# The causal edge of the second scores' pass: an additive mask product on TensorE, or a clamp and a 0/1 multiply on GpSimd

## The diff under test

The mask product of the second pass is left out of `pe_scores`. The input `amask_t` (0 or -3e38) becomes `keep_t` (1 or 0), of the same shape and place. GpSimd, after its three memsets on a diagonal unit's P, clamps the four triangles at 3e38 and then, after a wait on its own semaphore `clamp`, multiplies them by `keep_t`; "clear" is signalled by the multiply instead of the last memset. The exponential of the edge is now taken of scores without a mask. GpSimd also waits once for the two small loads (`nm`) ahead of its first parts.

```diff
-        amask_t = C(np.concatenate([blocks[b][:, 32 * b:32 * b + 32] for b in range(4)], axis=1))
+        keep_t = C(np.concatenate([blocks[b][:, 32 * b:32 * b + 32] == 0 for b in range(4)], axis=1)).astype(BF)
@@ pool_program
     pool.wait_ge(s["kinit_p"], 4)
+    pool.wait_ge(s["nm"], 32)
     for q in range(2):
         pool_parts(pool, v, s, 0, q)
     for h in range(H):
...
             pool.wait_ge(s["ex"], n + 1)
             pool.memset(w[:, 128:160], 0.0)
             pool.memset(w[:, 256:512].rearrange("p (b w) -> p b w", w=128)[:, :, 0:64], 0.0)
-            pool.memset(w[:, 448:480], 0.0).then_inc(s["clear"], 1)
+            pool.memset(w[:, 448:480], 0.0)
+            edge = w[:, 0:512]
+            edge = bass.AP(tensor=edge.tensor, offset=edge.offset, ap=[edge.ap[0], [160, 4], [1, 32]])
+            pool.tensor_scalar(edge, edge, 3.0e38, None, op0=ALU.min).then_inc(s["clamp"], 1)
+            pool.wait_ge(s["clamp"], h * NT + POS[t] + 1)
+            pool.tensor_tensor(edge, edge, v["keep_t"].rearrange("p (b w) -> p b w", w=32),
+                               op=ALU.mult).then_inc(s["clear"], 1)
@@ pe_scores
     bank = v["p"][f"s2_{n % STEP}"]
-    if g == t:
-        edge = bank[:, 0:512]
-        edge = bass.AP(tensor=edge.tensor, offset=edge.offset, ap=[edge.ap[0], [160, 4], [1, 32]])
-        pe.matmul(edge, v["idn16"], v["amask_t"].rearrange("p (b w) -> p b w", w=32), start=False, stop=False)
     for b in range(4):
```

More of the change, by code:

```diff
@@ L153, in prepare_inputs @@
         blocks = amask.T.reshape(4, 128, 128)
-        amask_t = C(np.concatenate([blocks[b][:, 32 * b:32 * b + 32] for b in range(4)], axis=1))
+        keep_t = C(np.concatenate([blocks[b][:, 32 * b:32 * b + 32] == 0 for b in range(4)], axis=1)).astype(BF)
         m = dict(shared)
         m.update(x_r=x_r, cos_k=cos_k, sin_k=sin_k, x_own=x_own, cos_o=cos_o, sin_o=sin_o,
-                 amask=amask, amask_t=amask_t)
+                 amask=amask, keep_t=keep_t)
         in_maps.append(m)
@@ L200, in layout @@
     v["amask"] = m("amask", 0, 1 * KB)
-    v["amask_t"] = m("amask_t", 1 * KB, 256)
+    v["keep_t"] = m("keep_t", 1 * KB, 256)
     v["cos_o"] = m("cos_o_sb", 176 * KB, 2 * KB)
@@ L289 @@
 q_mm q_pe q_cp q_a q_rope q_rot q_ready
-kinit_d kinit_k kinit_p k_mm k_ev v_mm v_ev s1 mx m_red m_hi m_lo mr_mm mr_ev s2 ex clear nm pv fin_rcp fin at0 at1
+kinit_d kinit_k kinit_p k_mm k_ev v_mm v_ev s1 mx m_red m_hi m_lo mr_mm mr_ev s2 ex clamp clear nm pv fin_rcp fin at0 at1
 e_mm e_ev e_st e_ag e_ln e_rstd n1
@@ L370, in sp_program @@
     stage_end(sp, s, 1)
-    sp.dma_start(v["amask_t"], d["amask_t"]).then_inc(s["nm"], 16)
+    sp.dma_start(v["keep_t"], d["keep_t"]).then_inc(s["nm"], 16)
     sp.dma_start(v["pick"], d["pick"]).then_inc(s["nm"], 16)
@@ L1300 @@
           ("sin_k", (128, 2048), F32), ("cos_o", (128, 1024), F32), ("sin_o", (128, 1024), F32),
-          ("amask", (128, 512), BF16), ("amask_t", (128, 128), BF16), ("ident16", (128, 128), BF16), ("rot", (64, 64), BF16),
+          ("amask", (128, 512), BF16), ("keep_t", (128, 128), BF16), ("ident16", (128, 128), BF16), ("rot", (64, 64), BF16),
           ("cvec", (128, 8), F32), ("pick", (128, 512), BF16)]
```

## The computation

```python
scores = jnp.einsum('bqhd,bkhd->bhqk', q_full, k_full) * softmax_scale
causal = jnp.tril(jnp.ones((S, S), dtype=bool))
scores = jnp.where(causal[None, None], scores, jnp.finfo(scores.dtype).min)
attn = jax.nn.softmax(scores, axis=-1)
out = jnp.einsum('bhqk,bkhd->bqhd', attn, v).reshape(B, S, H * VD)
```

## The kernel as it stood

| | |
|---|---|
| time, median of 3 runs | 2230.77 us (2230.44 to 2257.97) |
| the profiled execution's own time | 2230.53 us |
| its span on the slowest core | 2228.9 us (all cores 2225.4 to 2228.9) |
| PE (TensorE matmul) busy | 2099.7 us, 94% |
| PEld (TensorE weight load) busy | 1304.0 us, 59% |
| DVE (VectorE) busy | 1188.9 us, 53% |
| ACT (ScalarE) busy | 1073.5 us, 48% |
| POOL (GpSimd) busy | 253.8 us, 11% |
| mean granted TensorE clock | 0.973 of full speed |

### Profiler output for the unedited kernel

One profiled execution on the slowest core, in us unless ns is written; L12 is line 12 of the kernel. 1 busy time (PEld: TensorE's weight loads), 2 busy tenths in 40 slices (PEclk: granted clock), 3 DMA queues, 4 the chain that ended last, 5 costly groups with the idle time before them and its releaser, 6 DMA issues.

```text
span 2228.9 us, 57071 instructions; the slowest of 8 cores (2225.4 to 2228.9 us)
## 1 busy us (share of the span) xinstructions
PE 2099.7 (94%) x19528; PEld 1304.0 (59%) x19528; DVE 1188.9 (53%) x2650; ACT 1073.5 (48%) x2007; POOL 253.8 (11%) x1056
## 2 busy tenths in 40 slices
PE   4499999987999999999999999999999999999995
PEld 2166663433777777777777777777644444444552
DVE  0011115556878878878878878878211111114576
ACT  0112223554887887887888888877400000001453
POOL 1000003452101001001001001001001110000000
PEclk8699999996999999999999999999999999999998
DMA  9997888001000000000000000000277776555134
GB/s 156 169 168 126 132 137 147 10 4 23 9 10 12 10 9 12 10 10 12 10 10 12 10 10 12 10 10 12 46 144 134 133 133 132 116 117 96 39 114 151
DMA packets 66481, 145.73 MB, mean 65 GB/s; under 512 B 38432, under 2 KB 42912, under 8 KB 56224
## 3 DMA queue, kind: packets, MB, share of 16 engines
q0 software_dynamic: 17168, 99.76, 27.1%
q1 hardware_dynamic: 49040, 42.31, 6.9%
HBM read 216.63 MB, written 16.78 MB: 105 GB/s over the span
## 4 chain that ended last, share of the span: by engine, by line
PE 91%; DMA 3%; another core or an unknown queue 2%; issue 1%; DVE 1%; POOL 1%; ACT 1%; POOLq 0%; ACTq 0%; DVEq 0%; SPq 0%
PE psE L761 19%; PE pv L625 12%; PE s L604 12%; PE s L570 11%; PE psK L508 6%; PE psO L522 5%; PE wk L551 5%; PE psC L674 5%; PE s L586 5%; PE psZ L793 3%; PE wk L542 3%; PE psY L830 2%; DMA x<-x_r 2%; PE s L600 1%
## 5 line engine op out<-in xcount | busy, mean ns | idle before, releaser
L1166 DVE TENSOR_REDUCE pm<-s 128x1 f32<-128x512 f32 x896 | 614.8, 689 | 182.6 <-PE s L570 172.2
L963 ACT ACTIVATE P<-s 128x512 bf16<-128x512 f32 x1152 | 595.3, 604 | 68.3 <-PE s L604 65.2
L570 PE MATMUL s<-K,Q 128*128 128x512 bf16 x1152 | 442.0, 385 | 11.1 <-DVE pm L1166 5.8
L761 PE MATMUL psE<-wo,Q 128*128 128x512 bf16 x2048 | 444.5, 380 | 4.2 <-SPq L358 3.6
L625 PE MATMUL pv<-Vx,P 128*128 128x129 bf16 x4608 | 357.4, 219 | 0.7 <-POOL P L460 0.6
L761 PEld LDWEIGHTS psE<-wo,Q 128*128 128x128 bf16 x2048 | 200.6, 98 | 246.5 <-issue 7.1
L625 PEld LDWEIGHTS pv<-Vx,P 128*128 128x128 bf16 x4608 | 302.3, 97 | 70.8 <-issue 3.6
L604 PE MATMUL s<-Q,K 128*128 128x128 bf16 (+3 forms) x4608 | 341.7, 215 | 0.0
L604 PEld LDWEIGHTS s<-Q,K 128*128 128x128 bf16 x4608 | 282.1, 98 | 84.2 <-issue 51.3
L1096 DVE TENSOR_TENSOR x<-psE,xres 128x512 bf16<-128x512 f32 x64 | 44.3, 691 | 357.2 <-PE psE L761 357.1
L953 ACT CAST Vx<-wk 128x512 bf16<-128x512 f32 x256 | 153.3, 599 | 145.0 <-PE wk L551 144.8
(11 more groups left out here) (119 smaller groups left out, 1746.3 us busy)
## 6 DMA issues: line engine op xcount, KB each, us to landing
x<-x_r POOLq DMA_DIRECT2D x32, 1024.0 KB, 24.0
wo<-wo_r POOLq DMA_DIRECT2D x32, 1024.0 KB, 10.2
xres<-x_own SPq DMA_DIRECT2D x16, 1024.0 KB, 10.7
out<-x SPq DMA_DIRECT2D x32, 512.0 KB, 3.8
wqa<-wqa_r POOLq DMA_DIRECT2D x4, 2048.0 KB, 78.3
wqb<-wqb_r POOLq DMA_DIRECT2D x4, 2048.0 KB, 23.9
A<-A_r POOLq DMA_DIRECT2D x32, 128.0 KB, 10.4
B<-B_r POOLq DMA_DIRECT2D x4, 1024.0 KB, 18.1
```

The costliest lines, as they stand in the source:

```text
L570: pe.matmul(v["p"][f"s1_{n % 2}"][:], v["Q"][:, h * 1024 + t * 128:h * 1024 + t * 128 + 128], v["K"][h % 6][:, g * 512:(g + 1) * 512], sta ...
L761: mm = pe.matmul(v["p"][f"psE{t}"][:], v["Q"][:, h * 1024 + t * 128:h * 1024 + t * 128 + 128], v["wo"][k % 3][:, j * 512:(j + 1) * 512], s ...
L963: act.activation(v["P"][n % RING], v["p"][f"s2_{n % STEP}"][:], AF.Exp, scale=SOFTMAX_SCALE).then_inc(s["ex"], 1)
L1166: dve.reduce_max(top, v["p"][f"s1_{n % 2}"][:], axis=AX).then_inc(s["mx"], 1)
```

## Timing with the edit

Change in run time: -0.35%.

The changed kernel takes 2222.27 us against 2230.61 us for the kernel before, timed in turn with it (medians of 8 runs each). The ratio is 0.9965 with a 95% interval of 0.9951 to 0.9979, so 4.7 to 10.9 us less: a small gain that is clear of the noise, and well within 2%. (Some executions on all eight cores run with a lower TensorE clock on one die, which is why the highest runs of both kernels are near 2572 us; the ratio leaves them out.)

The account below looks back on a forecast made before the run. The prediction took TensorE to set the pace of attention, with GpSimd's added work fitting before its readers. From 2230.8 us it took off 14 us for the removed mask products, giving 2217 us, range 2209 to 2227.

Parts of the forecast that it names:

- TensorE bounds the stage: Attention stage: the chain that ended last runs 91% over PE; a mask product costs 0.06 us between starts, not 222 ns.
- All 256 products give their price: Mask products of the attention heads, 8 per head: removing each gives back about 0.055 us, with no place excepted.
- the forecast 14: Attention stage: 256 mask products at 0.055 us give back about 14 us, bounded by 10 and 18 us.
- The clear comes about 1 us later: GpSimd, before the weighted product: multiply some 0.43 us, clamp no dearer, plus a hand-off, delay "clear" about 1 us.
- This delay fits in front of the weighted products: Attention heads: the later clear still precedes its weighted product; GpSimd, busy 11% of the span, has room for 256 us more.
- The tightest place: Tile clearing behind the maxima's parts: clears end at 1014.94, weighted product near 1016.46, leaving 1.5 us, 1 us used.
- The strongest way to the other side: Clamp or multiply over twice the estimate: that tile misses by half a microsecond in each of 32 heads; about 2234 us.

## Afterwards

### Why the prediction was right, and where its sum was off

The main cause of the outcome: TensorE sets the pace of attention, and each mask product taken from it gives back 0.052 us on average, in seven of the eight places of a head. That shortens the 32 heads by 11.6 us (1063.5 to 1051.9 us). GpSimd's new work, a clamp and a multiply behind each clear, takes nothing measurable of it in the heads and 1.1 us at the end of the stage. With the product out and GpSimd left without the new work the heads took 1051.7 us, the same within 0.2 us. With the product made twice they took 1075.6 us, 12.1 us more.

Point by point:

- The forecast was 2217 us in a range of 2209 to 2227, within 2%. Measured were 2222.27 us. Direction and range held; the gain was 8.3 us (interval 4.7 to 10.9) where 14 were forecast.
- TensorE bounds the stage, so the product is worth the distance of starts and not its 222 ns. Right. The prediction took 0.055 us from starts that read 0.06 us apart. Measured over the seven places that gain, it is 0.055 us in a typical head (median), and 0.052 us as the mean of all heads (0.36 us a head by 7), since some heads gain less. The Trainium skill, "TensorE: Matmul & The Clock Gate", section "Back-to-back issue gap", gives the distance of isolated matmuls at the full clock as N / 2.4 + 2.5 ns, which would be 56 ns for 128 columns. For a sustained stream of weight loads and matmuls of 128 columns the same section has about 81 ns a matmul. The product here stands in a stream of the second kind, and its 55 ns, at a granted clock of 1.00, are near the first figure; the measurement decides.
- All 256 products give their price. This term was wrong, by 32 products and 1.8 us: in the third step of all heads but the last the wait that ends last is ScalarE's, not TensorE's own work. ScalarE runs a cast of 0.59 us, four exponentials of 2.06 us together and a cast of 0.62 us back to back, and TensorE's next unit waits for the bank that the second cast empties. That step kept its length (4.02 and 4.01 us on average). With the product twice, once or not at all, that unit's weight load starts 3.48 us after the step's start, and only the idle time in front of it changes (0.15, 0.20 and 0.26 us). With one unit of values' work moved out of it to the fourth step, the third step became 0.06 us shorter without the product, and then the fourth kept its length (4.62 us typical with and without). The heads gave 2.5 us less than the forecast 14: 1.8 for the missing place, and some 0.7 because a few heads gained less than the typical one. Why those did is open; they gained as little without GpSimd's new work, for the most part.
- The clear comes about 1 us later. Right: 1.1 us at the tail. Its parts were not: the multiply over 128 elements had been put at 0.43 us and took 0.43 (though one of the two rows behind that estimate was a subtraction and not a multiply), but the clamp, taken as no dearer, took 0.53 us.
- This delay fits in front of the weighted products. Right for the heads. The tightest place was named as the tile behind the maxima's parts, with 1.5 us of room of which 1 is used: after, its multiply ends at 1010.65 us and its weighted product, the fifth of a run that starts at 1010.86, comes near 1011.1, so about 0.4 us are left (core 5). The rows:

```profile
1010.23 0.42 POOL L466 TENSOR_TENSOR P<-P,keep_t 128x128 bf16<-128x128 bf16 x1
...
1010.86 0.62 PE L628 MATMUL pv<-Vx,P 128*128 128x129 bf16 x8
```

- What the prediction missed there: two diagonal tiles at the head's start queue on GpSimd one behind the other, so the second pays twice. It has about 0.7 us left now. With clamp and multiply doubled, that pair cost more than the tile that the prediction had named: the second step of a head, which uses the pair, grew by 2.3 us, the fourth, which uses the named tile, by 1.0 us, and the kernel took 2340 us. And with one unit of values' work moved, the change as it stands made PE wait 0.54 us for a clear in two of the 32 heads.
- The strongest way to the other side, that GpSimd's work costs over twice the estimate and a tile misses in every head, did not happen. The kernel with clamp and multiply made twice shows that the mechanism is real but was priced far too low: 2 to 5 us beyond the lost gain were stated, and the doubled work made the heads 117 us longer, 91 of them in PE's waits for the clears.
- At the end of the stage nothing hides the clear, and PE waits 1.72 us for the last tile where it waited 0.59 us. This term of 1.1 us was not in the sum.
- The output projection, untouched by the change, took 446.9 us on average where it took 445.4 us, and 449.4 and 449.9 us on two cores. On those two PE waits once for a block of its weights (2.3 us), and its clock in the first 40 us of the stage was granted at 0.89 and 0.90, where the cores of the kernel before had 0.93 to 0.96. It was 447.0 us without product and without the new work on GpSimd, and 446.6 us with the unit moved; with the product it was 445.4 us (twice) and 445.6 us (unit moved). It was 445.8 us with clamp and multiply made twice, where the product is missing too. So neither GpSimd's new work nor the missing product brings it about each time; with one execution of each kernel it looks like how the executions fell, and that is not shown. The row for the wait, changed kernel, core 6 (total us, times, longest):

```profile
PE psE L764 <- DMA wo<-wo_r: 2.3, 1, 2.3
```

The sum with the measured terms, mean of the cores: -11.6 in the heads, +1.1 at the tail, +1.5 in the projection and some -0.5 over all other stages make -9.5 us. The slowest core, which makes the time, gained 8.3 us.

### What to carry to other kernels

A small instruction taken out of a dense stream is worth its distance of starts in those stretches alone where its engine's own work ends last; in a loop of uneven steps, look at each step for a second engine that runs without a gap and empties a buffer that the first needs, and leave those steps out of the product. Moving work to an idle engine is free only as far as each result comes before its reader: count the room in time from the end of the work to the reader's start, for work queued in pairs twice, and don't take it from the busy share (31% busy cost 117 us, 22% cost 1.1). Then add the end of the stage, where nothing hides the added delay.

### What the runs showed of the hardware that I had not expected

- On GpSimd a clamp with one tensor input was slower than a multiply with two, over the same 128 x 128 bf16 elements in four strips of 32 columns: 530 against 428 ns on average over 256 of each. The Trainium skill, "GPSIMD Engine Reference", section "Engine selection", puts operations with one input near line rate and those with two at about half the speed of VectorE. By that the clamp should be the quicker of the two; at this size it was the slower, and the measured times decide.
- A dependent pair on GpSimd has 0.15 us between the end of the first and the start of the second (the clamp starts at 1588.09 and takes 0.53 us, the multiply starts at 1588.77), so a hand-off on its own semaphore costs a third of the multiply.
- A product can be free in both directions: taken out of the third step it saved 0.01 us on average, added there a second time it cost nothing, since that step's length is set by ScalarE.
